# Cross-attention on one core: row sums and Wv products placed between the maxima's transposes and their spread, three units on

## The diff under test

`sums_and_values` (row sums and the products with Wv) for unit `u0 - 3` moves to slot 0, behind the transposes of the maxima and ahead of their spread; the product that stood between these two now follows the spread (in units from 3 on). `acc` becomes two buffers. VectorE's reciprocal and division move one slot ahead; the product with Wo moves from slot 7 of one unit in four to slot 6 of the unit after it; the making of the folded queries moves one slot ahead, and VectorE takes them after the maximum of the slot and not before it. The projection of the next queries moves one slot back. The loop over units is written out on every engine but the DMA queue's. `ctx_raw` has six places and not eight, so the tail of the context shares places with the other groups and is loaded last. Small tensors are allocated in another order.

```diff
-        ctx_raw = sb("ctx_raw", [P, 8, D])
+        ctx_raw = sb("ctx_raw", [P, 6, D])
-        acc = sb("acc", [P, HQ])
+        acc = sb("acc", [P, 2, HQ])
...
         def over_slots(eng, slot):
-            for u0 in range(2):
+            for u0 in range(NU + 2):
                 for c in range(NC):
                     slot(0, u0, c)
-            with eng.Fori(0, NU // 8 - 1) as i:
-                for u0 in range(2, 10):
-                    for c in range(NC):
-                        slot(i * 2, u0, c)
-            for u0 in range(NU - 6, NU + 2):
-                for c in range(NC):
-                    slot(0, u0, c)
...
         def has_out(u0):
-            return u0 >= 5 and u0 % 4 == 1
+            return u0 >= 6 and u0 % 4 == 2
+        def divided(u0):
+            return 3 <= u0 <= NU + 1
...
             # DMA queue
-                for g in (0, 1, 4, 2, 3):
-                    if g == 4:
+                for g in range(5):
+                    if g == 0:
                         sp.wait_ge(tail_ready, b + 1)
...
             # ScalarE
-                if next_qk(u0) and c in (8, 11):
-                    take_qk(i + (u0 + 1) // 4, qk_half(u0), c // 11, (ps_x, ps_y))
+                if next_qk(u0) and c in (7, 10):
+                    take_qk(i + (u0 + 1) // 4, qk_half(u0), c // 10, (ps_x, ps_y))
...
             # VectorE
                     if k == 1:
-                        wait(dve, sum_ps, i * 4 + v0)
+                        wait(dve, sum_ps, v0 - 1)
...
-                    dve.tensor_tensor(acc[0:wk, :], q, p, ALU.add).then_inc(acc_done, 1)
+                    dve.tensor_tensor(acc[0:wk, v0 % 2, :], q, p, ALU.add).then_inc(acc_done, 1)
...
-                if next_qk(u0) and c in (8, 11):
-                    take_qk(i + (u0 + 1) // 4, qk_half(u0), c // 11, (ps_x, ps_y))
                 if c == 0 and weighed(u0):
...
                     dve.tensor_tensor(smax[0:w, :], ps_s[0:w, BANK[c], :], before, ALU.max).then_inc(max_done, 1)
+                if next_qk(u0) and c in (7, 10):
+                    take_qk(i + (u0 + 1) // 4, qk_half(u0), c // 10, (ps_x, ps_y))
                 if weighed(u0) and c >= 3:
                     accumulate(u0 - 1, c - 2)
-                if finished(u0) and c == 4:
-                    ... # reciprocal of the row sums
+                if divided(u0) and c == (3 if u0 <= NU else 0):
+                    invert(u0 - 3)
...
-                if finished(u0) and c == 5:
-                    ... # division
+                if divided(u0) and c == (4 if u0 <= NU else 1):
+                    divide(u0 - 3)
...
             # TensorE
+                def sums_and_values(v):
+                    pe.wait_ge(acc_done, 12 * v + 12)
+                    wait(pe, rinv_ready, v)
+                    wait(pe, att_ready, v)
+                    wait(pe, out_ready, v // 4)
+                    pe.wait_ge(qx_ready, min((v + 4) // 4 + 1, NT))
+                    pe.wait_ge(qy_ready, min((v + 4) // 4 + 1, NT))
+                    for o, cols in enumerate(even_odd(acc[:, v % 2, :])):
+                        last = pe.matmul(ps_x[T * o:T * o + T, 0:4 * T], ones[:], cols, start=True, stop=True)
+                    last.then_inc(sum_ps, 1)
+                    ... # waits for wv and pcT
+                    for m in range(4):
+                        for e in range(2):
+                            for t in range(KT):
+                                col = DH * (2 * (4 * (v % 2) + m) + e)
+                                last = pe.matmul(ps_y[DH * e:DH * e + DH, T * m:T * m + T], wv[:, t, col:col + DH],
+                                                 pcT[:, t, 4 * T * e + T * m:4 * T * e + T * m + T],
+                                                 start=t == 0, stop=t == KT - 1)
+                    last.then_inc(att_ps, 1)
...
                     last.then_inc(maxT_ps, 1)
-                if finished(u0) and c < LAG - 1:
-                    weigh(u0 - 2, NC - LAG + c)
-                if finished(u0) and c == 1:
-                    weigh(u0 - 2, NC - 1)
+                if divided(u0) and c == 0:
+                    sums_and_values(u0 - 3)
+                if u0 < 3 and finished(u0) and c == 0:
+                    weigh(u0 - 2, NC - LAG)
                 if weighed(u0) and c == 0:
                     pe.wait_ge(cmax_ready, i * 4 + u0)
                     for j in range(4):
                         last = pe.transpose(ps_c[:, P * j:P * j + P], cmax[:, j:j + 1].to_broadcast([P, P]), ident[:])
                     last.then_inc(cmax_ps, 1)
-                if finished(u0) and c == 3:
-                    ... # row sums and products with Wv, as above, for u0 - 2
+                if finished(u0) and c < LAG - 1 and (u0 >= 3 or c > 0):
+                    weigh(u0 - 2, NC - LAG + c)
+                if finished(u0) and c == 1:
+                    weigh(u0 - 2, NC - 1)
+                if u0 == NU + 1 and c == 3:
+                    sums_and_values(NU - 1)
...
-                if next_q(u0) and c == 5:
-                    transpose_x(i + (u0 + 2) // 4)
-                if has_out(u0) and c == 7:
-                    ... # product with Wo
-                if next_q(u0) and c == 7:
-                    make_q(ps_x, 0)
-                    make_q(ps_y, 1)
+                if has_out(u0) and c == 6:
+                    make_out()
+                if next_q(u0) and c == 6:
+                    transpose_x((u0 + 2) // 4)
+                if next_q(u0) and c == 8:
+                    make_q(ps_x, 0)
+                    make_q(ps_y, 1)
-                if next_qk(u0) and c in (7, 10):
+                if next_qk(u0) and c in (6, 9):
...
```

More of the change, by code:

```diff
@@ L76, in cross_attention @@
         smax = sb("smax", [P, HQ])
-        cmax = sb("cmax", [P, 4])
-        acc = sb("acc", [P, HQ])
+        acc = sb("acc", [P, 2, HQ])
         rinv = sb("rinv", [P, 4 * T])
@@ L82, in cross_attention @@
         ones = sb("ones", [P, T])
+        cmax = sb("cmax", [P, 4])
         ps_s = stack.enter_context(nc.psum_tensor("ps_s", [P, 3, 512], F32))
@@ L202, in ctx_place @@
             c, n = PV_GROUPS[g]
-            k = 6 if g == 4 else 3 * (g % 2)
+            k = 3 * (g % 2)
             return ctx_raw[:, k:k + n, :]
         tail_a, tail_b = ctx_hi[:, NC - 1, :], ctx_lo[:, NC - 1, :]
-        tail_raw_a, tail_raw_b = ctx_raw[:, 6, :], ctx_raw[:, 7, :]
+        tail_raw_a, tail_raw_b = ctx_raw[:, 0, :], ctx_raw[:, 1, :]
         def even_odd(a):
@@ L238, in load_ctx @@
                                  ).then_inc(ctx_in[g], 16)
-                    sp.dma_start(ctx_raw[64:P, 7:8, :], tail[bass.ds(b, 1), P:P + 64, :].rearrange("b p d -> p b d")
+                    sp.dma_start(ctx_raw[64:P, 1:2, :], tail[bass.ds(b, 1), P:P + 64, :].rearrange("b p d -> p b d")
                                  ).then_inc(ctx_in[g], 16)
@@ L262, in _ @@
                 load_ctxT(0, j)
-            for g in (0, 1, 4):
+            for g in range(2):
                 load_ctx(0, g)
@@ L266, in _ @@
             sp.dma_start(wo[:], Wo.rearrange("(t p) n -> p t n", p=P)).then_inc(wvo_in, 16)
-            for g in range(2, 4):
+            for g in range(2, 5):
                 sp.wait_ge(ctx_ready, g - 1)
@@ L427, in slot @@
                     split_ctxT(i * 2 + (u0 + 1) // 2, c // 3 - 1)
-                if next_q(u0) and c == 6:
+                if next_q(u0) and c == 7:
                     take_xT(i + (u0 + 2) // 4)
-                if next_q(u0) and c == 8:
+                if next_q(u0) and c == 9:
                     take_q(i + (u0 + 2) // 4, ps_y)
@@ L519, in accumulate, with invert, divide, add_out @@
                         dve.wait_ge(acc_done, i * 48 + (12 * v0 + k - 1))
-                        q = acc[0:wk, :]
-                    dve.tensor_tensor(acc[0:wk, :], q, p, ALU.add).then_inc(acc_done, 1)
+                        q = acc[0:wk, v0 % 2, :]
+                    dve.tensor_tensor(acc[0:wk, v0 % 2, :], q, p, ALU.add).then_inc(acc_done, 1)
+                def invert(v):
+                    dve.wait_ge(sum_ps, v + 1)
+                    wait(dve, att_ready, v)
+                    dve.reciprocal(rinv[:], ps_x[:, 0:4 * T]).then_inc(rinv_ready, 1)
+                def divide(v):
+                    dve.wait_ge(att_ps, v + 1)
+                    wait(dve, out_ps, v // 4)
+                    dve.wait_ge(rinv_ready, v + 1)
+                    dve.tensor_tensor(attT[:, 4 * (v % 2):4 * (v % 2) + 4, v // 2 % 2, :],
+                                      ps_y[:, 0:4 * T].rearrange("p (m q) -> p m q", m=4),
+                                      rinv[:].rearrange("p (m q) -> p m q", m=4), ALU.mult).then_inc(att_ready, 1)
+                def add_out(n):
+                    dve.wait_ge(out_ps, n + 1)
+                    dve.tensor_tensor(x1[:, n, :], ps_y[:, 0:D], x1[:, n, :], ALU.add).then_inc(out_ready, 1)
+                    dve.wait_ge(out_ready, n + 1)
```

(96 more changed lines are left out.)

## The computation

```python
# x: (16, 64, 256), context: (16, 1601, 256), 16 heads of 64, all float32
def xattn(x, context, Wq, Wk, Wv, Wo):
    q = heads(x @ Wq)                       # b h l d
    k = heads(context @ Wk)
    v = heads(context @ Wv)
    scores = einsum('bhld,bhrd->bhlr', q, k) * 64 ** -0.5
    attn = softmax(scores, axis=-1)
    return merge(einsum('bhlr,bhrd->bhld', attn, v)) @ Wo

x = x + xattn(layernorm(x), ctx_1024, Wq, Wk, Wv, Wo)
...
```

## The kernel as it stood

| | before |
|---|---|
| time, median of 3 | 1587.97 us (1586.99 to 1593.07) |
| profiled execution, its own time | 1587.03 us |
| its span | 1585.2 us |
| TensorE matmul busy | 1543.8 us (97%) |
| VectorE busy | 1196.7 us (75%) |
| ScalarE busy | 1031.9 us (65%) |
| GpSimd busy | 916.0 us (58%) |
| granted TensorE clock | 0.999 |

### Its profile

How to read it: one execution, slowest core, us unless ns; L and a number is a source line. 1 busy time by engine, 2 the same in 40 slices (tenths; PEclk the granted TensorE clock), 3 DMA queues, 4 the chain that set the end, 5 groups by cost and what they waited for, 6 DMA issues and landing times. The chain is left out here.

```text
span 1585.2 us, 27336 instructions
## 1 busy us (share of the span) xinstructions
PE 1543.8 (97%) x8912; PEld 1263.4 (80%) x8912; DVE 1196.7 (75%) x1777; ACT 1031.9 (65%) x1746; POOL 916.0 (58%) x590
## 2 busy tenths in 40 slices
PE   7899999999999999999999999999999999789999
PEld 6788788878887888788878887888788876568888
DVE  4777887778777787778777877787878798875555
ACT  4766776676677676776767667666776766653332
POOL 2756665666566666666666656666666655741220
PEclk9999999999999999999999999999999999999999
DMA  6211020201111111111111111111111100201110
GB/s 224 67 37 53 25 65 11 78 12 50 42 43 37 53 37 53 37 47 44 42 48 42 48 42 47 42 48 43 47 43 47 43 5 18 61 22 40 40 40 26
DMA packets 61946, 73.25 MB, mean 46 GB/s; under 512 B 4080, under 2 KB 60656, under 8 KB 61808
## 3 DMA queue, kind: packets, MB, share of 16 engines
q1 hardware_dynamic: 61808, 71.53, 14.7%
HBM read 70.47 MB, written 1.05 MB: 45 GB/s over the span
## 5 line engine op out<-in xcount | busy, mean ns | idle before, releaser
L317 POOL TENSOR_TENSOR pT_lo<-pex,pT_hi 128x512 fp32r<-128x512 f32 (+1 forms) x416 | 567.7, 1366 | 465.6 <-ACT pT_hi L410 462.5
L404 ACT ACTIVATE sT<-ps_s 128x512 f32<-128x512 f32 x416 | 247.8, 596 | 375.2 <-DVE smax L566 320.9
L566 DVE TENSOR_TENSOR smax<-ps_s,smax 128x512 f32<-128x512 f32 (+1 forms) x352 | 241.5, 686 | 137.1 <-PE ps_s L677 133.4
L521 DVE TENSOR_TENSOR acc<-acc,pex 128x512 f32<-128x512 f32 (+1 forms) x352 | 342.1, 972 | 0.2
L677 PE MATMUL ps_s<-qk_hi,ctxT_hi 128*128 128x512 f32 x832 | 333.2, 401 | 2.2 <-ACT sT L404 1.9
L698 PE MATMUL ps_o<-pT_hi,ctx_hi 128*128 128x512 f32 x832 | 332.1, 399 | 3.1 <-POOL pT_lo L317 2.9
L677 PE MATMUL ps_s<-qk_lo,ctxT_hi 128*128 128x512 f32 x832 | 324.7, 390 | 0.0
L677 PE MATMUL ps_s<-qk_hi,ctxT_lo 128*128 128x512 f32 x832 | 324.1, 390 | 0.0
L698 PE MATMUL ps_o<-pT_lo,ctx_hi 128*128 128x512 f32 x768 | 299.4, 390 | 0.0
L698 PE MATMUL ps_o<-pT_hi,ctx_lo 128*128 128x512 f32 x768 | 299.4, 390 | 0.0
L555 DVE TENSOR_TENSOR pex<-sT,ps_m 128x512 f32<-128x512 f32 x416 | 281.2, 676 | 18.2 <-PE ps_m L718 13.7
(11 more groups left out here) (180 smaller groups left out, 1880.3 us busy)
## 6 DMA issues: line engine op xcount, KB each, us to landing
ctxT_raw<-in_ctxT_dram SPq DMA_DIRECT2D x64, 416.0 KB, 3.9
ctx_raw<-in_ctx_dram SPq DMA_DIRECT2D x64, 384.0 KB, 3.9
w_raw<-in_experts_dram SPq DMA_DIRECT2D x10, 768.0 KB, 4.6
ctx_raw<-in_tail_dram SPq DMA_DIRECT2D x16, 128.0 KB, 4.4
wq<-in_Wq_dram SPq DMA_DIRECT2D x2, 512.0 KB, 5.8
wkT<-in_WkT_dram SPq DMA_DIRECT2D x2, 512.0 KB, 6.8
ctx_raw<-in_tail_dram SPq DMA_DIRECT2D x16, 64.0 KB, 4.4
wv<-in_Wv_dram SPq DMA_DIRECT2D x1, 1024.0 KB, 7.2
```

Source lines behind the costliest of these rows:

```text
L317: pool.tensor_tensor(pT_lo[0:w, m0 % NH_, :], pex[0:w, m0 % NP_, :], pT_hi[0:w, m0 % NH_, :].bitcast(F32), ALU.subtract).then_inc(lo_done, 1)
L404: act.activation(sT[:, c, :], ps_s[:, BANK[c], :], ACT.Copy).then_inc(s_ready, 1)
L521: dve.tensor_tensor(acc[0:wk, :], q, p, ALU.add).then_inc(acc_done, 1)
L566: dve.tensor_tensor(smax[0:w, :], ps_s[0:w, BANK[c], :], before, ALU.max).then_inc(max_done, 1)
```

## Forecast, written ahead of the run

The prediction took TensorE to bound the kernel where the change acts. Seams 6 us, Wo product 1 and last-maximum wait 2, less 1 for the tail, gave 8 us faster: 1580 us, range 1572 to 1591 us.

## Timing with the edit

Change in run time: +0.66%.

The changed kernel takes 1598.82 us (median of four runs, 1597.39 to 1599.94) against 1588.70 us before: a ratio of 1.0066, with an interval of 1.0054 to 1.0078. It is slower by about 10 us; the forecast was 1580 us, 8 us faster. The profiled execution took 1597.39 us, its span is 1595.6 us, the granted clock 0.999.

What follows compares the result with a forecast made beforehand.

Steps and rivals of the forecast that it cites:

- TensorE bounds the kernel: Where the change acts, last looped and first written-out units: TensorE is busy 398.09 of 400 us.
- looped and written-out units run alike: Loop over units: both kinds run equally dense on TensorE, so writing the loop out gains nothing.
- The seams between float32 and float32r matmuls: Around sums and Wv products: one float32 block loses some 0.28 us per unit, counted as 0.2, times 30 units: 6 us.
- The Wo product beside the transposes of x: Output product, now beside the transposes of x: saves about 1 us more over seven places.
- The wait for the last maximum: Maxima's transposes waiting for VectorE, 8.1 us in eight places: 2 us off, VectorE no longer waiting for ScalarE's high parts.
- One more block of Wv products in the tail of the kernel: Wv products of the last unit but one move into the kernel's tail: gives back about 1 us.
- The strongest way to a slower end: Without slot 3's 1.56 us pause, half the units lose 1 to 1.5 us: about 1600 us; slower by over 0.5%: 0.10.
- the sum's silent one: TensorE's order: the sum 6 + 1 + 2 - 1 has no term for the places that moved work leaves.

## Afterwards

### Why the prediction was wrong

The main cause of the 10 us by which the kernel became slower (1588.70 to 1598.82 us) is a wait that the prediction does not have: in every fourth unit TensorE, at its product with the context in slot 8, waits 1.24 us for the low parts of the weights that GpSimd makes, and 0.28 us again at slot 10. Over the seven such units the steps are 7 x 1.84 = 12.9 us longer than without waits, and TensorE's wait for low parts in the whole run rose from 2.9 to 14.9 us. The low parts came no later after the scores: from the end of the scores of slot 2 to the low parts for slot 8 ScalarE, VectorE and GpSimd took 16.7 us before and 16.6 us after, some 5 us of it VectorE's wait for the context's tail (its last 65 keys) and the splitting of it into high and low parts. TensorE's own work between the two places fell from 20.2 to 15.2 us, since the block of sums and Wv products (1.6 us, from slot 3) and the Wo product (3.5 us, from slot 7) went elsewhere. With the tail taken three slots later and TensorE's order left as changed, the time was 1580.22 us, 0.46% below the kernel before and not 0.66% above it; with the block put back into slot 3 in one unit of four, and its reciprocal out of the way, it was 1589.16 us, that of the kernel before, which took 1589.46 us beside it.

Point by point:

- *TensorE bounds the kernel, and looped and written-out units run alike.* The first held: TensorE is busy for 396 us of a stretch of 400 us after the change, too. The second was off by little: the written-out loop alone makes the kernel 0.12% faster (interval 0.02 to 0.22%), as VectorE's last maximum comes sooner (TensorE waits 5.9 us for it, not 8.1). The trace before had the sign of it: this wait is 1.07 to 1.18 us in six looped units and 0.76 us in the written-out one of the same kind.
- *The seams between float32 and float32r matmuls save 0.2 us in each of 30 units, 6 us.* Mis-sized. The two seams and one of the next did go, 0.28 us, but the transposes ahead of the sums take 0.53 us and not 0.36, and the spread behind the Wv products 0.41 and not 0.36: 0.22 us come back, and 0.06 us are left by these steps. The units without such waits in either kernel (8, 12, ... 28) became 0.12 us shorter, from 40.29 to 40.17 us, so the term is 2 to 4 us in all. The prediction had allowed for 0.08 us of seams inside the block without a row that shows one.
- *The Wo product beside the transposes of x saves 1 us.* This rested on no row, and it did not: with its seams it holds TensorE for 3.45 us beside the transposes, where it took 3.46 us between products with the context (3.27 us and a seam of 0.19).
- *The wait for the last maximum falls by 2 us, since VectorE no longer waits for ScalarE's high parts ahead of its maxima.* It fell by 5.8 us, from 8.1 to 2.3, 2.2 us of which the written-out loop gives alone. VectorE's waits for these high parts did fall, from 33.2 to 13.2 us between 400 and 1300 us; the term was too small.
- *One more block of Wv products in the tail of the kernel costs 1 us.* From the last spread of the maxima to the first matmul of the next layer 38.95 us pass where 38.25 did: 0.7 us.
- *The strongest way to a slower end: without the pause in slot 3 the last maximum comes late, 1600 us.* The pause was the right thing to doubt: VectorE had stood 2.40 us for the scores behind it in unit 17, and with the block back in slot 3 the loss went. The time was near, but the wait was another, so that is in part luck. The prediction tested it with VectorE's waits for scores, 93.9 us over some 22 units, 4.3 us each. After the change they are 95.0 us: VectorE had as much slack as ever, and TensorE lost time all the same, because in unit 17 VectorE waited for TensorE only up to slot 2 (until 706 us) and again from 729.5 us on; in between, where the low parts were late, its only pause was the 1.97 us that it stood for ScalarE's copies of the tail.

The step that failed is the sum's silent one: that work moved from one place of TensorE's order to another costs nothing where it leaves. It was cover there, and its absence cost 12.0 us of new waits, more than the 8 us of the sum. The trace before already showed the price of its absence: unit 1, which has neither the block nor the Wo product, waits 1.25 and 0.28 us for low parts there, at the same two slots, and the prediction took no notice of these waits (2.9 us in all, with one of 1.42 us at an earlier slot of unit 1).

What stays open is the share of each move. The Wo product's move alone cost some 4.6 us of the 12 that the change costs beside the written-out loop, which is what its waits of 0.4 us in seven units come to with the slower steps at them; the block's move was not tried without the Wo product's. How much a later tail would give in the kernel before was not tried either; the 17 us that it gave in the changed order are more than the loss. Nor did a run take apart why the 16.6 us did not shrink: without the block VectorE no longer stood 2.40 us for TensorE, and the tail was copied 1.2 us sooner after the scores, but from there to the low parts 7.83 us passed and not 6.75.

### What to carry to other kernels

Where TensorE is full, work of its own between an operand's producer and its consumer is cover for the other engines' chain, even if every engine has idle time on average; before such work is moved, measure the chain from producer to consumer and the work that stays between, in the unit with the least of it. A wait that shows in only one odd unit (the first, that lacks some of the work) can be a forecast of what the others will do once that work has gone, as it was here. When the chain is uncovered, shorten it at the place: here moving a tail that held VectorE for 5 us by three slots was worth more (17 us) than the change itself had lost (10 us).

### What the runs showed of the hardware

Four 128x128 float32 transposes step 0.36 us when a float32r product of 512 columns follows, and 0.53 us when float32 sums of 64 rows follow: a block of one type is not free of seams.

VectorE's splits of the context's tail in unit 17, subtractions of two tensors in SBUF with 256 elements each, took 0.42 us or 1.1 to 1.4 us. The long ones lie under a GpSimd instruction: after the change the one that started at 717.01 ended at 718.42, after GpSimd's of 716.65 had ended at 718.13. The other two long ones, of 1.08 us after and 1.28 us before, ended 0.28 us behind a GpSimd instruction as well. The Trainium skill ("SBUF — State Buffer", section "Who interferes with whom") says that a VectorE instruction with two inputs in SBUF contends with a GpSimd instruction that reads SBUF, and that the order of issue decides which of them blocks; this trace agrees, with 1.41 us there and 0.42 us for the next split, when GpSimd was idle.
